# Splitting the key-value weights of pairs 1 to 6 into high and low parts

## The diff under test

Pairs 1 to 6 are computed as pairs 7 to 15 were: in three products of high and low parts. The raw blocks still come through `kv_ring`. The high parts lie in `early_hi`, two pairs deep, on the addresses at which layer 0 keeps its first four square weights, so that part 1 waits for the product `r` and part 2 for `g`; the low parts lie in `early_lo`, on two slots of `raw`. For that the ring `raw` is turned by one slot, its second and third unit wait until the values of pairs 5 and 6 are made, and the other late tensors are laid out anew. A load into `kv_ring` waits for the low parts and no longer for the values product. The split of the context (`ctx hi`, `ctx lo`) stands earlier in its parts, and the orders of all four engines are new. Left out of the diff below are lists of semaphores and names of slots.

```diff
@@ -83,17 +83,17 @@
 
 TAKE = {
     "tensor":
-        "aaaaakaakkaaaaaakaarairekkrkkrererrrkkrkkrkerkskskkfkhfkkhfekhkffhfhhkfhkfhbbkkkkkkkbkkkkkkkbkkbkbbb"
-        "kfhkkkkfhfhkkkkkkkkkfkkkhkfhkkkkfkhkkqkklqkkplvqoplvqoqlpqvlpqlvpolvqpovlpovpovookkkkkfkhkkqkklqkkqp"
-        "lvlqoplvqopqlvplqpvolpvqovlpovpovoolfhlllllllllllll",
+        "aaaaakaakaaaaaaaarakrierkkkrererrrkkkrkekrekrkskkskkkfkhkfhkkkkkfkkkhffhfkhhkkfkhfkhkbkkkkkkkbkkkkkk"
+        "bkkkkbkbkbbbkfkhkkfkkkfhkhkkkkkkfkkkhfhkkkfkhkkqkkklqkkkplvqoplvqoqlpqvlpqlvpolvqpovlpovpovookkkkkfh"
+        "kkqkklqkkkpqvlqoplvqlpoqlvplqpvolpvqovlpovpovoolfhlllllllllllll",
     "scalar":
-        "aaaaaaaakakiaesaekekssskfehkfhewfhexfhwkxbkxwbkbbbxwbwkxfhwxfkhxkfwhwkfhxwqxlqwpxlvwqpxvwkqlxwqlpwqv"
-        "plqvwpxllvpqxvlpxvpwxvwxkwfhxwqwxlqxwpqvwlqkxplvwqlpxqwlvpqlvpwxplvqxvlpvpxwvxxfhwllll",
+        "aaaaeaaaaakwxieeaaekswxewxkssskwxfwhkfxwhfxehfxkhwkwkbxbwkbbbxbxwwkxfxwhkfhkfwwhxxfhwkxqwlqpxlvqwpxv"
+        "wlqwxqlpwqvlpqwvlpxvlpqxvlpxvwpkxvwxwkfhxxwqwlkqpxwqvlqwpxlvwqlxpqwlvpqlvpwvplxqvxlpxvpvwxwfhxllll",
     "vector":
-        "aaaeaaaaeaakarrrrrrrrrrkrrrrrrrrskasfkhffhhffhfhhkfhkbbbkbkbbbfkhfhfhkfhfkhkfhfhkllpllpvvlplplvplvlp"
-        "kvplvpvvlfhfhlklpllvlppvlplkpvlpvlpvlvpvvlfhfhllll",
+        "aaaaeaaaaaearrrrrrrrrrrkrrrrrrrkasskfhfhfkhffhfhhkfhkbbkbbkbbbkfhffhhfkhfkhkfhfhlklpllpvklvplplvplvl"
+        "pvplvpvvlfhfhlklpllvplpvlpklpvlpvlvplvpvvlfhfhllll",
     "gpsimd":
-        "akkedaaarrrrerrrrsswewxwxwxxbbwwxxxwwllxwxwxwxwwxwwxxxwxwxllwxwxwwxwxwxwwxxxxwllwx",
+        "kakedaaaerwrrxrerrrrwxwxwxssxwxxwwwxxwxbbwxxwwwwxllwxxwxwxwwxwwxxxwxwxllwxwwxwxwxwxwwxxxwxllwx",
 }
 
 
...
@@ -205,6 +205,8 @@
         pT = end.take(2, 2, 2, L)
         ge = end.take(FT, T)
         r3 = sb("r3", [P, 2, 3, 2 * J])
+        with ExitStack() as only_early_pairs:
+            early_lo = only_early_pairs.enter_context(nc.sbuf_tensor("early_lo", [P, 2, WP], F32R))
         raw = sb("raw", [P, RAW_RING, WP])
 
         vrow = raw[0:ALL_PAIRS, RAW_RING - 1, 0:4 * K3].rearrange("p (n x) -> p n x", n=2)
...
@@ -240,15 +242,21 @@
         xn2 = kT.rearrange("p c t -> p (c t)").rearrange("p (j e) -> p j e", e=E)
 
 
-        x2T, q1T = (sb(n, [P, C, T])[:] for n in ("x2T", "q1T"))
+
+        with ExitStack() as only_early_pairs:
+            early_hi = only_early_pairs.enter_context(nc.sbuf_tensor("early_hi", [P, 2, WP], F32R))
+
+        c_lo = sb("c_lo", [P, 2, 2, T], F32R)
+        brow = sb("brow", [P, 3, E])
+        mnT, x3, xnb = (sb(n, [P, J, E])[:] for n in ("mnT", "x3", "xnb"))
         probs = sb("probs", [P, 4, C * T])
         p2 = probs[:].rearrange("p r x -> p (r x)").rearrange("p (j x) -> p j x", j=J)
-        x3, xnb, mnT = (sb(n, [P, J, E])[:] for n in ("x3", "xnb", "mnT"))
-        oT, inverse_wide = x2T, q1T
-        brow = sb("brow", [P, 3, E])
         w_hi = [sb(f"w_hi_{half}", [P, SPLIT_RING, WP // 2], F32R) for half in range(2)]
         w_lo = [sb(f"w_lo_{half}", [P, SPLIT_RING, WP // 2], F32R) for half in range(2)]
-        c_lo = sb("c_lo", [P, 2, 2, T], F32R)
+
+        sb("gap", [P, 8])
+        x2T, q1T = (sb(n, [P, C, T])[:] for n in ("x2T", "q1T"))
+        oT, inverse_wide = x2T, q1T
 
         h_hi, h_lo = (w[:].rearrange("p (c t) -> p c t", c=C) for w in (v_hi, v_lo))
         c_hi = spread[:].rearrange("p s n -> p (s n)").rearrange("p (n hd t) -> p n hd t", n=2, hd=2)
@@ -298,14 +306,27 @@
         PRODUCTS = A1
         QB, SB3, TB, OB, CB, F1B = A0, A1, R0, R1, B0, (A0, A1)
 
+        def raw_slot(n):
+
+            return (n + RAW_RING - 1) % RAW_RING
+
         def raw_half(n, half):
 
-            return raw[:, n % RAW_RING, half * WP // 2:(half + 1) * WP // 2]
+            return raw[:, raw_slot(n), half * WP // 2:(half + 1) * WP // 2]
 
         def split_half(kind, m, half):
 
             n = UNITS.index((kind, m))
             return w_hi[half][:, n % SPLIT_RING], w_lo[half][:, n % SPLIT_RING], n + 1
+
+        def early_half(m, half):
+
+            columns = slice(half * WP // 2, (half + 1) * WP // 2)
+            return (part[:, (m - 1) % 2, columns] for part in (early_hi, early_lo))
+
+        def early_raw(m, half):
+
+            return kv_ring[:, m % KV_RING, half * WP // 2:(half + 1) * WP // 2]
 
         def half_used(n, half):
 
...
@@ -394,8 +415,11 @@
 
             def load_kv(m):
 
-                if m >= KV_RING:
-                    sp.wait_ge(s["v_made"], m - KV_RING + 1)
+                if m == KV_RING:
+                    sp.wait_ge(s["v_made"], 1)
+                elif m > KV_RING:
+                    sp.wait_ge(s["early_lo_made_0"], m - KV_RING)
+                    sp.wait_ge(s["early_lo_made_1"], m - KV_RING)
                 load(kv_in[m % KV_RING], (kv_ring[:, m % KV_RING], kvw[m]))
 
             def load_vrow(m):
@@ -411,10 +435,12 @@
             def load_unit(n):
 
                 kind, m = UNITS[n]
+                if n in (1, 2):
+                    sp.wait_ge(s["v_made"], SPLIT_PAIR - 2 + n)
                 if n >= RAW_RING:
                     sp.wait_ge(s["lo_made_0"], n - RAW_RING + 1)
                     sp.wait_ge(s["lo_made_1"], n - RAW_RING + 1)
-                load(raw_in[n % RAW_RING], (raw[:, n % RAW_RING], {"kv": kvw, "qo": qow, "fc1": fc1, "fc2": fc2}[kind][m]))
+                load(raw_in[n % RAW_RING], (raw[:, raw_slot(n)], {"kv": kvw, "qo": qow, "fc1": fc1, "fc2": fc2}[kind][m]))
 
             load(x_in, (xres[:], xt))
             load(cols_in, (consts_sb[:, :FIRST_CONSTS], consts[:, :FIRST_CONSTS]))
@@ -442,6 +468,7 @@
 
             for n, (kind, m) in enumerate(UNITS):
                 if n == RAW_RING:
+                    sp.wait_ge(s["v_made"], SPLIT_PAIR)
                     for j in range(J):
                         sp.wait_ge(VH[j].sem, VH[j].at("x2"))
                     load(brow_in, (brow[:], rows3.partition_broadcast(P)))
...
@@ -762,7 +789,7 @@
 
             def part_k():
 
-                for m in range(SPLIT_PAIR):
+                for m in range(1):
                     wk = kv_ring[:, m % KV_RING, 0:2 * C * K3].rearrange("p (hd c x) -> p hd c x", hd=2, c=C)
                     wv = kv_ring[:, m % KV_RING, 2 * C * K3:].rearrange("p (c x) -> p c x", c=C)
...
@@ -783,38 +810,38 @@
                             last = mm(tok(VB3)[:, h, :], ctxT[:, c, h * P:(h + 1) * P], wv[:, c, :], c == 0, c == 1)
                     last.then_inc(s["v_made"], 1)
 
+                for m in range(1, ALL_PAIRS):
+                    early = m < SPLIT_PAIR
+                    for half in range(2):
+                        if early:
+                            (hi, lo), made = early_half(m, half), m
+                            hi_made, lo_made = s[f"early_hi_made_{half}"], s[f"early_lo_made_{half}"]
+                        else:
+                            hi, lo, made = split_half("kv", m, half)
+                            hi_made, lo_made = s[f"hi_made_{half}"], s[f"lo_made_{half}"]
+                        if half == 0:
+                            hi, lo = (w.rearrange("p (hd c x) -> p hd c x", hd=2, c=C) for w in (hi, lo))
+                        else:
+                            hi, lo = (w.rearrange("p (c x) -> p c x", c=C) for w in (hi, lo))
+                        for n, (w, x) in enumerate(((hi, ctxT_hi), (hi, ctxT_lo), (lo, ctxT_hi))):
+                            yield f"{('keys', 'values')[half]} {m} part {n}"
+                            if n == 0:
+                                pe.wait_ge(hi_made, made)
+                                pe.wait_ge(s[("k_read", "v_read")[half]], m)
+                                if m == 1 and half == 0:
+                                    pe.wait_ge(AE.sem, AE.at("ctx hi"))
+                            if n == 1 and m == 1 and half == 0:
                                 pe.wait_ge(GE.sem, GE.at("ctx lo"))
+                            if n == 2:
+                                pe.wait_ge(lo_made, made)
+                            for i in range(2):
+                                for c in HALVES:
+                                    start, stop = n == 0 and i == 0 and c == 0, n == 2 and c == C - 1
+                                    if half == 0:
+                                        last = mm(chan(KB)[:, i, :], w[:, i, c, :], x[:, c, :], start, stop, skip_group_check=True)
+                                    else:
+                                        last = mm(tok(VB3)[:, i, :], x[:, c, i * P:(i + 1) * P], w[:, c, :], start, stop, skip_group_check=True)
+                        last.then_inc(s[("k_made", "v_made")[half]], 1)
 
             def part_l():
...
@@ -1093,6 +1120,9 @@
                 return half(1)
 
             def part_e():
+                yield "ctx hi"
+                act.wait_ge(AA.sem, AA.at("ctxT"))
+                act.copy(ctxT_hi[:], ctxT[:]).then_inc(AE.sem, AE.one("ctx hi"))
                 yield "aT"
                 act.wait_ge(PE_.sem, PE_.at("a"))
```

(32 more changed lines are left out.)

## What the kernel has to compute

```python
def _cross_attention(q_in, kv_in, wq, bq, wk, bk, wv, bv, wo, bo, bias_k, bias_v):
    b, q_len, _ = q_in.shape
    t = kv_in.shape[1]
    qh = (q_in @ wq + bq).reshape(b, q_len, H, K)
    kh = (kv_in @ wk + bk).reshape(b, t, H, K)
    vh = (kv_in @ wv + bv).reshape(b, t, H, K)
    kh = jnp.concatenate([kh, jnp.broadcast_to(bias_k, (b, 1, H, K))], axis=1)
    vh = jnp.concatenate([vh, jnp.broadcast_to(bias_v, (b, 1, H, K))], axis=1)
    scale = jnp.sqrt(jnp.asarray(K, q_in.dtype))
    logits = jnp.einsum('bqhk,bthk->bhqt', qh, kh) / scale
    weights = jax.nn.softmax(logits, axis=-1)
    ctx = jnp.einsum('bhqt,bthk->bqhk', weights, vh).reshape(b, q_len, H * K)
    return ctx @ wo + bo
# layer 3 calls it with kv_in = ctx_2048 twice (wk1, wv1, then wk2, wv2)
```

## Where the time went without the edit

| | before |
|---|---|
| time, median of 3 | 226.59 us (226.19 to 226.65) |
| profiled execution, its own time | 226.26 us |
| profiled execution, span of the slowest core | 224.5 us (cores 222.8 to 224.5) |
| granted TensorE clock | 1.000 on die 0, 0.999 on die 1 |
| busy, share of the span | TensorE 209.4 us (93%), its weight loads 179.2 us (80%), VectorE 133.9 us (60%), ScalarE 122.1 us (54%), GpSimd 99.5 us (44%) |
| chain that ended last, by engine | TensorE 54%, VectorE 23%, ScalarE 7%, issue 6% |
| DMA | 27.92 MB, mean 124 GB/s |

### One profiled run, no edit

One profiled execution on the slowest core, in us unless ns is written; L12 is line 12 of the kernel. 1 busy time (PEld: TensorE's weight loads), 2 busy tenths in 40 slices (PEclk: granted clock), 3 DMA queues, 4 the chain that ended last, 5 costly groups with the idle time before them and its releaser, 6 DMA issues.

```text
span 224.5 us, 5548 instructions; the slowest of 8 cores (222.8 to 224.5 us)
## 1 busy us (share of the span) xinstructions
PE 209.4 (93%) x2147; PEld 179.2 (80%) x2147; DVE 133.9 (60%) x301; ACT 122.1 (54%) x276; POOL 99.5 (44%) x94
## 2 busy tenths in 40 slices
PE   7689999999999999989989999999899999997995
PEld 6456788678788898769768899989788888986994
DVE  3529579965786595667535457766356567646400
ACT  2311419026154469359477687775776777662820
POOL 4434225940101724675526664439486353335500
PEclk9999999999999999999999999999999999999999
DMA  5996954043465643556205322166423231244001
GB/s 137 276 298 174 354 150 133 11 96 31 109 134 221 182 122 99 108 149 187 96 0 176 107 96 98 19 162 201 140 96 118 93 118 55 93 134 150 3 0 47
DMA packets 11194, 27.92 MB, mean 124 GB/s; under 512 B 2432, under 2 KB 5392, under 8 KB 10912
## 3 DMA queue, kind: packets, MB, share of 16 engines
q1 hardware_dynamic: 11024, 27.04, 42.3%
q0 software_dynamic: 144, 0.52, 0.7%
HBM read 27.28 MB, written 0.28 MB: 123 GB/s over the span
## 4 chain that ended last, share of the span: by engine, by line
PE 54%; DVE 23%; ACT 7%; issue 6%; DVEq 5%; DMA 3%; POOL 1%; SPq 0%; ACTq 0%; POOLq 0%
PE ps L459 50%; DMA second_area<-in_ctx 3%; DVE first_area L1308 3%; DVE st L1234 2%; ACT v_hi L1085 2%; PE ps L910 2%; DVE c_lo L1537 2%; ACT probs L1071 2%; ACT second_area L1085 1%; DVEq L1303 1%; DVE red L1448 1%; PE ps L469 1%; DVE mv L1236 1%; DVE probs L1400 1%; DVE r L1476 1%
## 5 line engine op out<-in xcount | busy, mean ns | idle before, releaser
L1628 POOL TENSOR_TENSOR w_lo<-raw,w_hi 128x512 fp32r<-128x512 f32 x54 | 70.5, 1320 | 67.1 <-ACT w_hi L1209 66.0
L1209 ACT CAST w_hi<-raw 128x512 fp32r<-128x512 f32 x54 | 32.7, 626 | 4.7 <-PE ps L459 2.8
L1147 ACT COPY kT<-ps 128x512 f32<-128x512 f32 x16 | 9.4, 590 | 27.0 <-PE ps L459 27.0
L459 PE MATMUL ps<-first_area 128*128 128x256 f32 (+5 forms) x108 | 21.7, 373 | 1.4 <-DVE first_area L1247 1.4
L459 PEld LDWEIGHTS ps<-first_area 128*128 128x128 f32 (+4 forms) x108 | 15.6, 184 | 6.5 <-issue 4.0
L1537 DVE SCALAR_TENSOR_TENSOR c_lo<-ps,consts_sb,spread 128x256 fp32r<-128x256 f32 x32 | 14.0, 478 | 9.4 <-ACT spread L1195 9.4
L1548 POOL TENSOR_TENSOR rs<-mv,minus_half 128x1 f32<-128x1 f32 x14 | 8.0, 570 | 22.1 <-DVE mv L1238 17.1
L1175 ACT ACTIVATE second_area<-ps,consts_sb 128x256 f32<-128x256 f32 x32 | 13.5, 474 | 5.5 <-PE ps L459 5.5
L1596 POOL TENSOR_TENSOR first_area<-first_area 128x512 f32<-128x512 f32 x8 | 10.2, 1273 | 11.4 <-DVE first_area L1308 11.3
L1195 ACT ACTIVATE spread<-ps,consts_sb 128x256 fp32r<-128x256 f32 x32 | 13.4, 469 | 3.2 <-PE ps L459 3.2
L459 PE MATMUL ps<-v_hi,w_hi 128*128 128x256 f32 x80 | 14.2, 299 | 0.9 <-ACT v_hi L1085 0.8
(11 more groups left out here) (182 smaller groups left out, 464.2 us busy)
## 6 DMA issues: line engine op xcount, KB each, us to landing
raw<-in_qow SPq DMA_DIRECT2D x16, 512.0 KB, 3.6
raw<-in_kvw SPq DMA_DIRECT2D x9, 512.0 KB, 4.7
kv_ring<-in_kvw SPq DMA_DIRECT2D x7, 512.0 KB, 4.8
vb<-value_biases SPq DMA_DIRECT2D x16, 128.0 KB, 4.9
raw<-in_fc SPq DMA_DIRECT2D x4, 512.0 KB, 3.4
second_area<-in_sq SPq DMA_DIRECT2D x1, 1024.0 KB, 9.0
first_area<-in_sq SPq DMA_DIRECT2D x1, 1024.0 KB, 12.2
consts_sb<-in_consts SPq DMA_DIRECT2D x1, 834.0 KB, 6.4
```

The lines of the kernel that those rows point to most:

```text
L459: return pe.matmul(out, lhsT, rhs, start=start, stop=stop, **kw)
L1147: act.copy(kT3[:, 2 * m:2 * m + 2, :, 0:L].rearrange("p hd b l -> p (hd b) l"), ps[:, KB, :].rearrange("p (n l) -> p n l", l=L)).then_inc( ...
L1209: act.copy(w_hi[half][:, n % SPLIT_RING], raw_half(n, half)).then_inc(s[f"hi_made_{half}"], 1)
L1628: gp.tensor_tensor(w_lo[half][:, n % SPLIT_RING], raw_half(n, half), w_hi[half][:, n % SPLIT_RING].bitcast(F32), ALU.subtract)\
```

## On the chip

New time over old: 1.0030, so close to no change.

| | before | changed |
|---|---|---|
| median of 20 runs | 226.31 us | 226.84 us |
| ratio changed to before | | 1.0030 (95% interval 1.0017 to 1.0042) |
| profiled execution, span of the slowest core | 224.5 us | 224.9 us |

A forecast was written before the change was run, and what follows sets the result against it. TensorE was taken to bound the kernel where the change acts. Twelve halves, 0.29 us less each, save 3.5 us; 3.5 x 0.75 = 2.6 us, so 226.6 - 2.6 = 224.0 us, range 222.0 to 226.6 us.

The forecast's parts named there:

- three quarters: Share of the 3.5 us TensorE saving expected as gain, since shorter fillers help little where scan and norms lead: 2.6 us.
- the sum: Twelve halves at 0.29 us less each save 3.5 us on TensorE; times 0.75 gives 2.6 us off 226.6 us.
- TensorE bounds the kernel here: Where pairs 1 to 6 run: TensorE, busy 93% of the span, holds chain pieces of 13.85 and 6.97 us.
- The added work lies off TensorE and costs nothing: Twelve ScalarE casts, 7.5 us, and twelve GpSimd subtractions, 15.8 us, fall on engines busy 54% and 44%; no cost was subtracted.
- The new orders draw later key work forward: Where scan and norms lead, the new orders partly move later key work forward, bringing the gain to about three quarters.
- The way to the other side: Slower case, chance 0.12: two waits of 1.3 us at the norms and a late load of about 2.5 us, 227.7 us.
- GpSimd's inverse deviations at the norms: Slower case: in GpSimd's fixed order subtractions stand among inverse deviations the chain awaits; two waits of 1.3 us.
- a late load of pairs 8 and 9: Slower case: these loads now wait until the values of pairs 5 and 6 are made; one late load, about 2.5 us.
- 3.5 us: TensorE's full saving over the twelve halves of pairs 1 to 6, before the factor 0.75.
- 0.29 us forecast for a half: On TensorE, a full-float half takes 1.73 us, a split half about 1.44 us, so 0.29 us less each.

## Afterwards

### Why the prediction was wrong

**What was forecast.** A gain of 2.6 us to 224.0 us, three quarters of what the shorter products save on TensorE, with the added casts and subtractions beside the path. Measured were 226.84 us for 226.31, a ratio of 1.0030 (1.0017 to 1.0042), 0.7 us slower.

**The main cause.** The split products save what they were to save, and the rest of the change costs more. With full-float products put back into the changed kernel, and its casts, subtractions, loads and orders kept, the time rose from a ratio of 1.0030 to 1.0132: in the new order the products are worth 2.3 us, close to the 2.6 us of the sum, and all the rest costs 3.0 us. The sum had no term for the rest, and that is the step that failed. Of the 3.0 us a run shows 1.0: twelve added GpSimd subtractions that hold up VectorE.

**"TensorE bounds the kernel here" failed for the old order.** It was read from a TensorE that is busy for 93% of the span and from two long pieces of the chain, 13.85 and 6.97 us. But only 37 of the 88 products of the first piece work on these weights, and 7 of about 40 of the second; and much of what TensorE does there is filler that covers the time of VectorE and ScalarE between dependent steps. With the split products alone in the old order, and no casts, subtractions or new orders, TensorE was busy 1.4 us less (208.0 for 209.4) and the kernel took as long as before (ratio 1.0009, 0.9994 to 1.0023). Ten of the twelve halves, worth 2.9 us by the forecast, made it 0.3 us shorter up to layer 1's first scores, where the saved time turned into waits, such as 0.55 us for 0.25 ahead of the transposes of layer 0's second norm. Behind them a VectorE subtraction that now started after a GpSimd one, and not before it, took 1.96 us for 1.23 and lost more than that. In-order filler that ends just when the awaited data come looks exactly like a bound. In the new order the same products are worth 2.3 us, all of TensorE's busy time that they save, so there TensorE does bound.

**"The added work lies off TensorE and costs nothing" failed, by 1.0 us.** With the twelve added subtractions of GpSimd cut from 512 to 8 columns the ratio went from 1.0030 to 0.9984 (0.9975 to 0.9994). The traces show how: two VectorE instructions of the shift of the second token half, 0.61 us together in the kernel before, took 1.62 us in the changed kernel while a GpSimd subtraction ran from 55.35 us on, and 0.61 us again without it, and TensorE waited 0.93 us for them. The longer of the two took 1.35 to 1.36 us on each of the eight cores, against 0.35 us. Another, the squaring in the feed-forward, went from 0.43 to 1.13 us in the same way, but its stretch didn't get longer by it. The Trainium skill, SBUF — State Buffer, section "Who interferes with whom", has the rule: a VectorE instruction with two SBUF inputs contends with a GpSimd instruction that reads SBUF, and the order in which the two are issued decides which of them blocks. The traces agree: the stretched instructions are of that kind, each started 0.1 to 0.5 us after the GpSimd instruction that it met, and the two ended 0.15 and 0.28 us after it, where they take 0.35 and 0.43 us alone.

**"The new orders draw later key work forward" failed.** They put it off. Ahead of the first scan of layer 0 there are 1.4 us less of key-value products, and up to the last scan 1.6 us less again; 2.6 us more of them stand between the group norm and layer 1's scores. From the stretch of layer 2, 0.8 us of them are gone, and it got no shorter (18.42 for 18.27 us); in the stretch of the first attention of layer 3, which TensorE fills, there are 0.7 us more and the stretch is 0.7 us longer. Putting one such part of TensorE's order back ahead of the second attention, before the norm of the second token half, gave a ratio of 1.0013 (1.0000 to 1.0025), 0.4 us less, not clear of the changed kernel's interval.

**Halves that save nothing.** Four of the twelve halves in the kernel before, and a little over two in the changed kernel, run while VectorE's scan leads; that stretch took 16.11 us before, 16.15 us in the changed kernel, and 16.14 us with full-float products in the new order. The forecast allowed for this by a factor of three quarters. The measured 2.3 of 3.5 us are two thirds, but the factor rested on key work drawn forward, which didn't happen, so that it came out near is in part luck.

**The way to the other side.** As the way to a slower kernel, at 227.7 us, the prediction named GpSimd's inverse deviations at the norms, late by 1.3 us twice behind subtractions, and a late load of pairs 8 and 9, 2.5 us. (Added to 224.0 us these parts give 229.1 us and not 227.7.) The deviations weren't late: the first of the second token half waited 0.28 us for VectorE and not the other way round. The subtractions cost what they do by holding up VectorE. For a load of later key-value weights ScalarE waited at 77.5 us, 0.75 us on the slowest core, but TensorE's idle time in that stretch stayed at nothing. A late load there was, but another one: that of query weights, for which ScalarE waited 1.16 us and TensorE 0.99 us behind it, at 108 us. On the median core the stretch in which it lies is only 0.15 us longer than before; on the slowest core, which sets the time, it is 0.6 to 0.7 us longer (18.94 for 18.24 to 18.35 us).

**What stays open.** Of the 3.0 us, 1.0 is shown by a run. For the other 2.0 the traces name, and no run isolates, the 0.7 us of the first attention, the late load's 0.6 to 0.7 us on the slowest core, and 0.5 us of the second attention. In that one stands VectorE's scaling of probabilities, whose instructions met GpSimd's subtractions for the later weights more often: 0.43 us as a rule, and in the changed kernel once 1.47 us,

```profile
181.19 1.47 DVE L1562 TENSOR_TENSOR second_area<-second_area,r 128x256 f32<-128x256 f32 x1
```

16 of them, in both attentions, take 9.0 us for 7.3 (mean of the cores), with the added subtractions at full size or cut. Two runs that moved letters of the orders to win back such waits, one of them with the subtractions cut, made the kernel slower (1.0135 and 1.0119), by a new wait of 2.53 us and, on three or four of the cores, a lower clock behind it. What the casts and the changed waits of the loads cost was not tried alone.

### What to carry to other kernels

A TensorE that is busy throughout is a bound only if shortening its work moves the awaited data too, and that depends on the order: the same products were worth nothing in the old one and 2.3 us in the new. So try the shorter work alone, in the old order, before the rest is built. Price moved work by whom it meets: twelve subtractions on an engine that was busy for 44% of the span cost 1.0 us, and the traces show VectorE's instructions with two SBUF inputs standing still beside them. In a kernel of fixed interleaved orders, count how much work each stretch of the new order holds against the old one, since work that is put off looks like a gain until it comes due. And read a stretch on the slowest core too: a median of 0.15 us hid 0.7 us there.

### What the runs showed of the hardware

- One VectorE instruction of 128x128 floats that takes 0.35 us took 1.36 us beside a GpSimd subtraction of 128x512. One of 128x1024 took 1.96 us for 1.23 when it started 0.41 us after a GpSimd subtraction; where it started 0.17 us before one, it kept its 1.23 us, and the two GpSimd instructions took 3.46 us for 2.50. So which starts first decides who is held up, and a shift of about half a microsecond ahead switched such a loss on.
- With one moved product part, TensorE waited 2.51 to 2.53 us at the same place on all eight cores. On four of them the granted clock fell behind the wait: on the slowest core it was 0.59 in the following 3 us, and products ran 0.86 us for four and not 0.47, so about the lower of the clock's two levels (1.2 and 2.4 GHz). On the other four it stayed at 1.00. The drop cost about 1.4 us (43.1 for 41.7 us in the stretch behind it). The Trainium skill, TensorE: Matmul & The Clock Gate, section "What's actually happening", has it that the engine is throttled to 1.2 GHz when idle and that activity releases it; the four cores whose clock fell agree, while the same wait left the others at full clock.
- Records of a mixed stream mislead if they are summed from start to start: a split product starts 0.03 us after the last float32 record ahead of it, where float32 records follow one another at 0.22 us, so part of the float32 work is booked to the split products. Summed with their neighbours, 4 float32 records and the half behind them took 2.67 us in the kernel before (57.38 to 60.05 us) and 2.36 us with a split half (56.72 to 59.08 us, the split products alone), 0.31 us less, close to the 0.29 us forecast for a half.
